# One gathered tile in sixty-five fetched by SyncE, row by row, and ScalarE's square root put ahead of its load issues

## The chip, the cores and the metric

The kernel runs on one core of a Trainium2 chip. A core has five engines with an instruction stream each: TensorE (PE), VectorE (DVE), ScalarE (ACT), GpSimd (POOL) and SyncE (SP), which has no arithmetic on tensors and here only issues DMAs. They share an on-chip memory of 128 partitions (SBUF) and are ordered by semaphores. Sixteen DMA engines move data between it and the device memory (DRAM below); DMAs are issued by SP, ACT and POOL. The metric is the device time of one execution in microseconds (us).

## The reference

One layer of a graph network over 50,000 nodes of 128 features and 25,000 edges of 32 features:

```
h   = max(layernorm(x), 0)                              # 50000 x 128
m   = relu(concat(h[src], h[dst], edge) @ Wm1 + bm1)    # 25000 x 128
m   = relu(m @ Wm2 + bm2)
agg = segment_sum(m, dst, 50000)                        # dst is sorted
u   = relu(concat(h, agg) @ Wu1 + bu1)
out = x + h + (u @ Wu2 + bu2)
```

## The kernel before

**Stage 1** has 49 steps. A step takes 512 edges and 1024 nodes. The rows x[src] and x[dst] of its 512 edges are gathered in eight tiles of 128 rows ("ends", tile `xg`, a ring of four steps), a row to a partition. A gather is one indirect DMA issued by POOL, which reads 128 indices from SBUF (`ends_all`), so there are 392 of them. At most three are outstanding on a counter of issues (`AHEAD`), and the first gather of step s waits until PE has transposed the ends of step s - 4 (`s_tre`), since it writes into their slot.

DVE takes the statistics of the eight tiles of ends (`stat_of_ends`, L455) and of the step's nodes (L446), works out the variance, and waits for ACT, which takes the square root (`root`, L595); then it forms the scale and shift, normalises the ends (`normalise`, L520), and adds x to h of the nodes. ACT normalises the nodes (L600) and does the reads of PSUM with bias and relu. ACT also issues the loads of later nodes and edges (`load_nodes`, `load_edges`; L260, L269) and the stores of both scratch arrays. PE transposes ends and nodes (L713, L722) and does the products. All five streams are written out by hand, in the order in which they stand in the code; nothing schedules them. DVE, ACT and PE run most of their steps in a loop with four steps to an iteration; POOL's 392 gathers stand one after the other.

**Early units.** For the first groups of nodes, which receive most edges, a part of the segment sum is done within stage 1: four edge tiles make a unit, 11 units in all. SP loads a unit's block of scratch into `hu_e` (L331), DVE adds the sum that PE made (`add_early`, L538, at the end of every fourth step from step 7), and SP stores the block (L333) and waits for the store to land before it loads the next. Beside these 22 transfers and its issues at the start, SP does nothing in stage 1. `hu_e` is the first of the four blocks of `xh_i`; the other three are not used before stage 2.

**Stage 2** takes 98 groups of 512 nodes: a one-hot matrix by DVE or ACT, the sum over the edges by PE, the second layer, and the store. POOL splits the messages in a high and a low part there, and SP issues loads and stores.

The lines that matter below: POOL's gathers L360 to L372, DVE's L448 to L456 and L515 to L523, ACT's `body` from L641, SP's early units L326 to L333.

Of the kernel before, what the change touches and what calls it, by code (L numbers as in the profile page):

```python
# [15 lines left out]
P = 128  # L16
# [11 lines left out]
AHEAD = 3  # L28

EARLY = (16, 8, 4, 4, 4, 4, 4)  # L30
GROUP_OF = [g for g, n in enumerate(EARLY) for _ in range(n // 4)]
UNITS = len(GROUP_OF)
assert GROUPS == 2 * STEPS and (NEW - LAST) % 4 == 0
assert 4 + sum(EARLY) == STEPS - 1

# [19 lines left out]
def below(s, k):  # L55

    return not isinstance(s, int) or s < k


def build(nc, x, ends, dst_rows, dst_cols, edge_t, wm1, bm1, wm2, bm2, wu1, bu1, wu2, bu2, out):  # L60
    with ExitStack() as ctx:
# [6 lines left out]
        def sem(name):  # L68
            return ctx.enter_context(nc.semaphore(name))
# [36 lines left out]
        s_xg = [sem(f"ends_gathered{i}") for i in range(4)]  # L106
        s_last = [sem(f"last_ends_gathered{t}") for t in range(8)]
        s_made = sem("gathers_issued")
        s_stat = sem("stat")
# [34 lines left out]
        def load_hu(sp, g, slot):  # L144
            sp.dma_start(hu_i[:, slot, :], hu_d[g]).then_inc(s_ldh[slot], 16)
# [63 lines left out]
        with ExitStack() as one:  # L209
# [72 lines left out]
            def sync_1(sp):  # L282
# [60 lines left out]
                for g in range(4):  # L343
                    load_hu(sp, g, g)
                    load_xh(sp, g, g)
                store_hu(sp, STEPS - 1, (STEPS - 1) % 2)
                store_xh(sp, STEPS - 1, (STEPS - 1) % 2)

            def gpsimd_1(pool, tiles):
                pool.iota(base_i[:], [[0, 1]], base=0, channel_multiplier=W).then_inc(s_cst, 1)  # L350
                pool.iota(up_i, [[1, ET]], base=1, channel_multiplier=0).then_inc(s_cst, 1)
                pool.iota(down_i, [[-1, ET]], base=ET, channel_multiplier=0).then_inc(s_cst, 1)
                pool.iota(node_i, [[1, 4], [4, P]], base=0, channel_multiplier=0).then_inc(s_cst, 1)
                pool.iota(minus_i[:], [[-W, GROUPS]], base=0, channel_multiplier=0).then_inc(s_cst, 1)
# [3 lines left out]
                pool.wait_ge(s_idx, 16)  # L358

                for s in range(STEPS):  # L360
                    slot, use = s % 4, s // 4
                    if s >= 4:
                        pool.wait_ge(s_tre, 2 * (s - 3))
                    for t in range(8):
                        n = 8 * s + t
                        if n >= AHEAD:

                            pool.wait_ge(s_made, n - AHEAD + 1)
                        pool.indirect_dma_start(  # L369
                            xg[:, slot, t, :], None, x,  # L370
                            bass.IndirectOffsetOnAxis(ap=ends_all[:, s, t:t + 1], axis=0), engine_sem=s_made
                            ).then_inc(s_xg[slot] if s < STEPS - 1 else s_last[t], 16)  # L372
# [60 lines left out]
            def vector_1(dve, tiles):  # L433
# [13 lines left out]

                def stat_of_ends(s, slot, use):  # L448

                    if below(s, STEPS - 1):  # L450
                        dve.wait_ge(s_xg[slot], 128 * use + 128)
                    for t in range(8):
                        if not below(s, STEPS - 1):
                            dve.wait_ge(s_last[t], 16)
                        ins = dve.bn_stats(bn[:, (slot + 1) % 2, t, :], xg[:, slot, t, :])  # L455
                    ins.then_inc(s_stat, 1)  # L456
# [57 lines left out]

                def normalise(s, slot):  # L515

                    dve.wait_ge(s_stat, STAT * (s + 2))
                    half = (slot + 1) % 2
                    for t in range(8):
                        ins = dve.tensor_scalar(xg[:, slot, t, :], xg[:, slot, t, :], rstd[:, half, t:t + 1],  # L520
                                                shift[:, half, t:t + 1], ALU.mult, ALU.add)
                        if t % 4 == 3:
                            ins.then_inc(s_zv, 1)  # L523
# [15 lines left out]

                def body(s, slot, use):  # L540
                    prev, after = (slot - 1) % 4, (slot + 1) % 4
# [29 lines left out]
                    if at_least(s, 1):  # L571
                        normalise(s - 1, prev)
                    if not below(s, STEPS - 1):
# [7 lines left out]
                    if below(s, STEPS):  # L581
                        stat_of_ends(s, slot, use)
# [515 lines left out]
```

## Time and profile before

| | us |
|---|---|
| median of three runs | 780.13 (779.27 to 781.43) |
| the profiled execution | 777.58 |
| its span, first to last instruction | 775.8 |
| POOL busy | 540.9 (70%) |
| DVE busy | 684.9 (88%) |
| PE busy | 687.5 (89%) |
| ACT busy | 624.3 (80%) |

The profile is of one execution. Busy time leaves out waits, register work and the issue of DMAs by SP and ACT (these show as SPq and ACTq). A row "A <- B: t, n, m" among the waits says that A's engine was idle t us in n times, m at the longest, until B released it; in a timeline that idle time stands in square brackets. The granted clock of PE was at full speed for nearly all of the span (0.997 in the mean).

### The profile page before, as it was taken

The numbers are of one execution on the slowest core, as the hardware profiler recorded it, in microseconds if no ns is written. First come the engines' busy times: TensorE is split into PE (matmuls) and PEld (weight loads), VectorE is DVE, ScalarE is ACT, GpSimd is POOL, SyncE is SP. The second block draws the span as 40 slices with busy tenths as digits, with TensorE's granted clock in tenths as the row PEclk, the third lists the DMA queues.
The fourth block names the chain that finished last, engine by engine and source line by source line (L and its number), as shares of the span: only waits on it lengthen the run. The fifth ranks groups of instructions, "written<-read, shape, count | busy, mean of one in ns | idle before, by whom it ended". The sixth has DMA issues, their size and how long they took to land.

```text
span 775.8 us, 18396 instructions
## 1 busy us (share of the span) xinstructions
PE 687.5 (89%) x3154; PEld 415.6 (54%) x3155; DVE 684.9 (88%) x2348; ACT 624.3 (80%) x1434; POOL 540.9 (70%) x740
## 2 busy tenths in 40 slices
PE   0398999999999899988998899998999999999997
PEld 0154444444444444444444445444777877776765
DVE  2898999999999999988988999885999999998886
ACT  0587888888888888888888788887878889888885
POOL 7777777777777777777777777763776666555552
PEclk9999999999999999999999999999999999999999
DMA  5565676767676767667676667555779999999998
GB/s 135 141 216 192 218 237 216 241 205 237 216 248 217 231 213 224 207 208 228 220 245 220 213 204 242 194 199 185 248 234 297 321 357 346 349 352 343 362 357 296
DMA packets 102924, 190.34 MB, mean 245 GB/s; under 512 B 15481, under 2 KB 16892, under 8 KB 102896
## 3 DMA queue, kind: packets, MB, share of 16 engines
q1 hardware_dynamic: 49824, 87.46, 33.2%
q10 hardware_dynamic: 40528, 76.89, 27.9%
q0 software_dynamic: 12544, 25.72, 13.2%
q14 instruction: 22, 0.18, 0.1%
q8 instruction: 6, 0.10, 0.0%
HBM read 110.13 MB, written 79.87 MB: 245 GB/s over the span
## 4 chain that ended last, share of the span: by engine, by line
DMA 37%; issue 22%; PE 12%; ACT 10%; DVE 6%; POOL 6%; ACTq 3%; POOLq 3%; SPq 1%; DVEq 0%
DMA xg<-x_in,hu_i 32%; POOL xg L369 4%; ACT dist L952 3%; ACT high L943 3%; DVE xg L520 2%; PE bank L991 2%; PE bank L1025 2%; PE bank L992 2%; POOLq L192 1%; DMA hu_i<-hu_scratch 1%; PE bank L713 1%; PE bank L762 1%; DMA xh_scratch<-xh_o 1%; PE bank L722 1%; ACT u_t L976 1%
## 5 line engine op out<-in xcount | busy, mean ns | idle before, releaser
L369 POOL DMA_INDIRECT xg<-x_in,hu_i x392 | 393.5, 1004 | 120.0 <-DMA xg<-x_in,hu_i 104.5
L859 POOL TENSOR_TENSOR low<-msgs,high 128x128 fp32r<-128x128 f32 x259 | 128.0, 506 | 86.3 <-ACT high L943 83.1
L600 ACT ACTIVATE zn<-xn,shift,rstd 128x128 f32<-128x128 f32 x392 | 160.3, 483 | 1.8 <-DVE shift L497 1.8
L991 PE MATMUL bank<-hot,low 128*128 128x512 f32 x259 | 116.6, 450 | 9.7 <-POOL low L859 4.1
L889 DVE TENSOR_SCALAR hot<-node,dst_f,minus_base 128x512 fp32r<-128x512 f32 x185 | 103.6, 598 | 11.9 <-issue 6.4
L520 DVE TENSOR_SCALAR xg<-xg,rstd,shift 128x128 f32<-128x128 f32 x392 | 106.9, 352 | 0.1
L1025 PEld LDWEIGHTS bank<-w_out,u_t 128*128 128x128 f32 x784 | 99.2, 191 | 13.8 <-issue 6.0
L729 PE MATMUL bank<-ht,w_uh 128*128 128x512 f32 x196 | 104.9, 617 | 1.1 <-ACT ht L619 0.9
L1025 PE MATMUL bank<-w_out,u_t 128*128 128x128 f32 x784 | 105.0, 277 | 0.2 <-ACT u_t L976 0.2
L992 PE MATMUL bank<-hot,high 128*128 128x512 f32 x259 | 102.2, 395 | 0.0
L713 PE MATMUL bank<-ident,xg 128*128 128x128 f32 x392 | 64.8, 289 | 41.7 <-DVE xg L520 41.6
L446 DVE BATCH_NORM_STATS2 bn<-xn 128x6 f32<-128x128 f32 x392 | 94.1, 275 | 0.2
L455 DVE BATCH_NORM_STATS2 bn<-xg 128x6 f32<-128x128 f32 x392 | 80.3, 275 | 14.9 <-DMA xg<-x_in,hu_i 14.5
L713 PEld LDWEIGHTS bank<-ident,xg 128*128 128x128 f32 x392 | 41.9, 142 | 93.0 <-DVE xg L520 92.5
L943 ACT ACTIVATE high<-msgs 128x128 fp32r x259 | 70.0, 298 | 12.8 <-issue 11.0
L722 PE MATMUL bank<-ident,zn 128*128 128x128 f32 x392 | 52.6, 278 | 29.8 <-ACT zn L600 29.8
L912 DVE TENSOR_TENSOR hu_i<-bank,hu_i 128x512 f32<-128x512 f32 x98 | 66.8, 682 | 12.0 <-PE bank L992 9.7
L619 ACT ACTIVATE ht<-bank,b_u 128x512 f32<-128x512 f32 x98 | 66.5, 678 | 11.0 <-PE bank L729 11.0
L991 PEld LDWEIGHTS bank<-hot,low 128*128 128x128 f32 x259 | 48.7, 188 | 44.5 <-issue 19.0
L923 DVE TENSOR_TENSOR xh_o<-bank,xh_i 128x512 f32<-128x512 f32 x98 | 66.5, 679 | 2.1 <-PE bank L1025 1.2
L506 DVE TENSOR_TENSOR xh_o<-zn,xn 128x512 f32<-128x512 f32 x98 | 67.3, 689 | 0.0
L722 PEld LDWEIGHTS bank<-ident,zn 128*128 128x128 f32 x392 | 46.7, 143 | 36.6 <-issue 29.3
(92 smaller groups left out, 1124.7 us busy)
## 6 DMA issues: line engine op xcount, KB each, us to landing
hu_i<-hu_scratch SPq DMA_DIRECT2D x98, 256.0 KB, 4.4
xh_i<-xh_scratch SPq DMA_DIRECT2D x98, 256.0 KB, 4.4
out<-xh_o SPq DMA_DIRECT2D x97, 256.0 KB, 4.4
hu_scratch<-ht ACTq DMA_DIRECT2D x48, 512.0 KB
xh_scratch<-xh_o ACTq DMA_DIRECT2D x48, 512.0 KB
xn<-x_in ACTq DMA_DIRECT2D x44, 512.0 KB, 3.7
xg<-x_in,hu_i POOLq DMA_INDIRECT x392, 2.9
edge<-edge_t_in ACTq DMA_DIRECT2D x45, 64.0 KB
```

What stands on the lines that cost most here:

```text
L369: pool.indirect_dma_start(xg[:, slot, t, :], None, x, bass.IndirectOffsetOnAxis(ap=ends_all[:, s, t:t + 1], axis=0), engine_sem=s_made).th ...
L446: return dve.bn_stats(bn[:, slot % 2, 8 + t, :], xn[:, slot, t, :])
L520: ins = dve.tensor_scalar(xg[:, slot, t, :], xg[:, slot, t, :], rstd[:, half, t:t + 1], shift[:, half, t:t + 1], ALU.mult, ALU.add)
L600: ins = act.activation(zn[:, slot % 2, t - 8, :], xn[:, slot, t - 8, :], ACT.Relu, bias=shift[:, slot % 2, t:t + 1], scale=rstd[:, slot % ...
L713: ins = pe.transpose(p_tr[q][:, j * P:(j + 1) * P], xg[:, slot, 4 * q + j, :], ident[:])
L722: ins = pe.transpose(p_tr[2 + q][:, j * P:(j + 1) * P], zn[:, slot % 2, 4 * q + j, :], ident[:])
L729: pe.matmul(p_hu[:], w_uh[:], ht[:, slot % 2, 2 + n, :], start=True, stop=True).then_inc(s_hus, 1)
L859: return pool.tensor_tensor(low[:, at, :], msgs[:, k, :], high[:, at, :].bitcast(F32), ALU.subtract)
L889: return dve.tensor_scalar(hot[:, at, :], node[:], dst_f[:, bass.ds(k, 1)], minus_base[:, bass.ds(g, 1)], ALU.subtract, ALU.is_equal)
L991: pe.matmul(to, low[:, at, :], hot[:, at, :], start=start, stop=False, skip_group_check=True)
L992: return pe.matmul(to, high[:, at, :], hot[:, at, :], start=False, stop=stop, skip_group_check=True)
L1025: ins = pe.matmul(to[:, j * D:(j + 1) * D], u_t[:, slot % 2, j * P:(j + 1) * P], w_out[:], start=True, stop=True)
```

## The change

Six of the 392 tiles of ends, the eighth tile of steps 7, 15, 23, 31, 39 and 47 (`BY_ROW`), are no longer gathered by POOL. SP loads their 768 indices into a row of SBUF (`row_i`), reads eight at a time into registers, and issues one DMA of one row (512 bytes) for each. The 128 rows of a tile land in a buffer of their own (`far`, in the three unused blocks of `xh_i`); in the other steps with the last ring slot, the eighth tile still is POOL's gather, but into `far` too. DVE waits for these tiles by a semaphore of their own ahead of their statistics, and its loop has eight steps to an iteration so that it knows which semaphore it is. SP's rows stand between the loads and stores of the early units: 128 rows ahead of the first unit, then 96 rows between load and store of one unit and 32 after the load of the next. Before SP loads the first block of `xh` for stage 2 it waits until the ends of step 47 are normalised. On ACT, `root(s)` moves from behind the issues of two loads to ahead of them.

```diff
+BY_ROW = range(7, STEPS - 1, 8)
...
+            far = xh_i[:, 1:4, :].rearrange("p a (b d) -> p (a b) d", d=D)
+            row_i = hu_i[0:1, 1:3, :].rearrange("o a w -> o (a w)")[:, 0:P * len(BY_ROW)].bitcast(I32)
...
-                for half in range(2):
-                    sp.wait_ge(s_sto[half], 64)
-                for unit, g in enumerate(GROUP_OF):
+                sp.dma_start(row_i, row_ends).then_inc(s_rows, 16)
+                row_regs = [sp.alloc_register(f"row{i}") for i in range(8)]
+
+                def fetch_rows(n, rows):
+                    for p in rows[::8]:
+                        sp.load(row_regs, row_i[0:1, n * P + p:n * P + p + 8])
+                        for i, reg in enumerate(row_regs):
+                            sp.dma_start(far[p + i:p + i + 1, 2 * n + 1, :],
+                                         x[bass.ds(sp.snap(reg, min_val=0, max_val=N - 1), 1), :]).then_inc(s_row, 16)
+
+
+                def load_early(unit):
                     if unit:
                         sp.wait_ge(s_est, 16 * unit)
-                    sp.dma_start(hu_e, hu_d[g]).then_inc(s_eld, 16)
+                    sp.dma_start(hu_e, hu_d[GROUP_OF[unit]]).then_inc(s_eld, 16)
+
+                def store_early(unit):
                     sp.wait_ge(s_eadd, unit + 2)
-                    sp.dma_start(hu_d[g], hu_e).then_inc(s_est, 16)
+                    sp.dma_start(hu_d[GROUP_OF[unit]], hu_e).then_inc(s_est, 16)
+
+                sp.wait_ge(s_rows, 16)
+                for n in range(len(BY_ROW)):
+                    if n:
+                        load_early(2 * n - 1)
+                        fetch_rows(n, range(0, 96))
+                        store_early(2 * n - 1)
+                        load_early(2 * n)
+                        fetch_rows(n, range(96, P))
+                    else:
+                        fetch_rows(0, range(P))
+                        for half in range(2):
+                            sp.wait_ge(s_sto[half], 64)
+                        load_early(0)
+
+                    sp.wait_ge(s_row, 16 * P * (n + 1))
+                    store_early(2 * n)
...
                     load_hu(sp, g, g)
+                    if g == 0:
+
+                        sp.wait_ge(s_zv, 2 * (STEPS - 1))
                     load_xh(sp, g, g)
...
                     for t in range(8):
-                        n = 8 * s + t
+                        if t == 7 and s in BY_ROW:
+                            continue
+                        to, landed = xg[:, slot, t, :], s_xg[slot] if s < STEPS - 1 else s_last[t]
+                        if t == 7 and slot == 3:
+                            to, landed = far[:, use, :], s_far
...
+                        elif slot == 3 and t == 7:
+                            if eighth == 3:
+                                dve.wait_ge(s_far, 16 * turn + 16)
+                            else:
+                                dve.wait_ge(s_row, (16 * P) * turn + 16 * P)
+                            of = far[:, use, :]
...
-                run_steps(dve, STEPS + 1, 4, STEPS - 2, 4, body)
+                run_steps(dve, STEPS + 1, 8, STEPS - 2, 8, body)
...
                     prev = (slot - 1) % 4
+                    root(s)
                     if at_least(s, 2) and below(s, STEPS - 2):
                         act.wait_ge(s_xs, 2 * (s - 1))
                         load_nodes(act, s + 2, (slot + 2) % 4)
                     if at_least(s, 3):
                         act.wait_ge(s_m1, s - 2)
                         load_edges(act, s + 1, (slot + 1) % 4)
-                    root(s)
```

SP's stream, from its last table loads to the first early units, before (the names are tiles, `early` the list of early tiles):

```order
L320 DMA early<-early_tiles_scratch 1x16
L320 DMA early<-early_tiles_scratch 1x8
L320 DMA early<-early_tiles_scratch 1x5x4
L331 DMA xh_i<-hu_scratch 128x512
L333 DMA hu_scratch<-xh_i 128x512
```

and after, the first eight rows of the first tile and the beginning of the next eight:

```order
L327 DMA early<-early_tiles_scratch 1x5x4
L333 DMA hu_i<-row_ends_in 1x768
L338 TENSOR_LOAD hu_i
L341 ISA
L340 DMA xh_i<-x_in 1x128
L341 ISA
L340 DMA xh_i<-x_in 1x128
...
L338 TENSOR_LOAD hu_i
L341 ISA
L340 DMA xh_i<-x_in 1x128
```

A row costs SP a fused register operation (ISA) and a DMA, and eight rows a load of registers; the first early unit's load, which stood right behind the table loads, now stands behind 16 such blocks.

ACT's stream at the head of a step in its loop, before:

```order
L260 ISA
L260 DMA xn<-x_in 128x2x512
L647 REGISTER_ALU
L269 ISA
L269 DMA edge<-edge_t_in 32x512
L594 ISA
L595 ACTIVATE sd<-var,eps 128x16
L618 ISA
L619 ACTIVATE ht<-bank,b_u 128x512
```

and after:

```order
L647 ACTIVATE sd<-var,eps 128x16
L697 ISA
L267 ISA
L267 DMA xn<-x_in 128x2x512
L700 REGISTER_ALU
L276 ISA
L276 DMA edge<-edge_t_in 32x512
L670 ISA
L671 ACTIVATE ht<-bank,b_u 128x512
```

The root (`sd<-var`) has moved past two DMA issues and the register work for them; the next ACTIVATE keeps all of them ahead of it.

## Rows read from the trace of the kernel before

**Rows 1.** The page's chain of waits, by line: share of the span.

```profile
DMA xg<-x_in,hu_i 32%; POOL xg L369 4%; ACT dist L952 3%; ACT high L943 3%; DVE xg L520 2%; PE bank L991 2%; PE bank L1025 2%; PE bank L992 2%; POOLq L192 1%; DMA hu_i<-hu_scratch 1%; PE bank L713 1%; PE bank L762 1%; DMA xh_scratch<-xh_o 1%; PE bank L722 1%; ACT u_t L976 1%
```

**Rows 2.** POOL's timeline, first and last gather: start, us, engine, line, tile, count, idle before.

```profile
3.70 1.13 POOL L369 DMA_INDIRECT xg<-x_in,hu_i  x1 [0.95 <-DMA hu_i<-ends_in]
...
515.59 0.94 POOL L369 DMA_INDIRECT xg<-x_in,hu_i  x1 [0.30 <-DMA xg<-x_in,hu_i]
```

**Rows 3.** POOL's waits, whole span: us in total, times, longest.

```profile
POOL xg L369 <- DMA xg<-x_in,hu_i: 104.5, 343, 0.3
...
POOL xg L369 <- PE bank L713: 0.6, 2, 0.3
```

**Rows 4.** DVE's timeline: the add of step 7, steps 20, 24, 29, the last add.

```profile
100.15 0.69 DVE L538 TENSOR_TENSOR xh_i<-bank,xh_i 128x512 f32<-128x512 f32 x1
...
230.65 1.63 DVE L455 BATCH_NORM_STATS2 bn<-xg 128x6 f32<-128x128 f32 x8
...
271.21 1.64 DVE L455 BATCH_NORM_STATS2 bn<-xg 128x6 f32<-128x128 f32 x8
...
322.75 1.65 DVE L455 BATCH_NORM_STATS2 bn<-xg 128x6 f32<-128x128 f32 x8 [1.00 <-DMA xg<-x_in,hu_i]
...
511.55 0.67 DVE L538 TENSOR_TENSOR xh_i<-bank,xh_i 128x512 f32<-128x512 f32 x1
```

**Rows 5.** Waits of stage 1, 60 to 520 us, whole core.

```profile
DVE r L481 <- ACT sd L595: 21.8, 33, 2.1
```

**Rows 6.** Timeline of the head of step 28 on DVE and ACT (ACTq: its issues).

```profile
304.33 0.16 DVE L476 SCALAR_TENSOR_TENSOR var<-pair,sq 128x16 f32<-128x16 f32 x1
...
304.91 0.35 ACTq L269 DMA_DIRECT2D edge<-edge_t_in  x1
...
305.38 0.31 ACT L595 ACTIVATE sd<-var,eps 128x16 f32<-128x16 f32 x1 [0.93 <-DVE var L476]
...
305.73 0.25 DVE L481 RECIPROCAL r<-sd 128x16 f32<-128x16 f32 x1 [0.46 <-ACT sd L595]
```

**Rows 7.** The chain in order of time, end of stage 1: start, us, what.

```profile
484.69 3.99 DMA xg<-x_in,hu_i
...
508.45 0.65 PE bank L713 x4
...
532.67 0.88 PE bank L729 x2
```

**Rows 8.** Stretch of stage 1: busy us of PE, PEld, DVE, ACT, POOL; clock; DMA; GB/s.

```profile
100.00:312.00 212.00, 195.28 (x792) 101.00 (x791) 197.28 (x819) 178.90 (x398) 163.06 (x161) 1.00 0.69 226
```

**Rows 9.** SP's timeline: last table loads; two register-addressed DMAs of stage 2.

```profile
31.20 1.34 SPq L320 DMA_DIRECT2D early<-early_tiles_scratch  x3
...
562.96 0.33 SPq L148 DMA_DIRECT2D xh_i<-xh_scratch  x1
563.49 0.35 SPq L837 DMA_DIRECT2D out<-xh_o  x1
```

**Rows 10.** SP's one-row and small loads by line: duration in ns, least, median, most.

```profile
L314 SPq DMA_DIRECT2D ranges<-ranges_scratch x1: 243/243/243, 29.2 to 29.2; - x1
...
L320 SPq DMA_DIRECT2D early<-early_tiles_scratch x3: 215/254/790, 31.2 to 31.8; - x3
```

**Rows 11.** Register loads by line, eight registers (L192's least: four): ns, least, median, most.

```profile
L192 POOLq TENSOR_LOAD <-ranges x24: 326/566/1137, 542.4 to 762.5; - x24
...
L173 DVEq TENSOR_LOAD <-ranges x1: 852/852/852, 54.0 to 54.0; - x1
```

**Rows 12.** SP's waits for early stores; landing of a small load (count, KB, us).

```profile
SPq L331 <- DMA hu_scratch<-xh_i: 27.0, 10, 4.6
...
b_m<-bm_in SPq DMA_DIRECT2D x2, 0.5 KB, 3.3
```

**Rows 13.** PE's transposes of step 7 ending; POOL's first gather of step 11.

```profile
108.69 0.66 PE L713 MATMUL bank<-ident,xg 128*128 128x128 f32 x4 [0.47 <-DVE xg L520]
...
119.54 0.94 POOL L369 DMA_INDIRECT xg<-x_in,hu_i  x1 [0.31 <-PE bank L713]
```

More of the change, by code:

```diff
@@ L33 @@
 assert GROUPS == 2 * STEPS and (NEW - LAST) % 4 == 0
-assert 4 + sum(EARLY) == STEPS - 1
+assert 4 + sum(EARLY) == STEPS - 1 and UNITS == 2 * len(BY_ROW) - 1
 def run_steps(eng, total, first, last, unroll, body):
@@ L57, in below, with build @@
     return not isinstance(s, int) or s < k
-def build(nc, x, ends, dst_rows, dst_cols, edge_t, wm1, bm1, wm2, bm2, wu1, bu1, wu2, bu2, out):
+def build(nc, x, ends, row_ends, dst_rows, dst_cols, edge_t, wm1, bm1, wm2, bm2, wu1, bu1, wu2, bu2, out):
     with ExitStack() as ctx:
@@ L107, in build @@
         s_last = [sem(f"last_ends_gathered{t}") for t in range(8)]
+        s_far, s_rows, s_row = sem("far_tiles_gathered"), sem("indices_of_rows_loaded"), sem("rows_fetched")
         s_made = sem("gathers_issued")
@@ L358, in gpsimd_1 @@
                 pool.wait_ge(s_idx, 16)
+                n = 0
                 for s in range(STEPS):
@@ L369, in gpsimd_1 @@
                         pool.indirect_dma_start(
-                            xg[:, slot, t, :], None, x,
-                            bass.IndirectOffsetOnAxis(ap=ends_all[:, s, t:t + 1], axis=0), engine_sem=s_made
-                            ).then_inc(s_xg[slot] if s < STEPS - 1 else s_last[t], 16)
+                            to, None, x, bass.IndirectOffsetOnAxis(ap=ends_all[:, s, t:t + 1], axis=0),
+                            engine_sem=s_made).then_inc(landed, 16)
+                        n += 1
                     if s == 0:
@@ L446, in stat_of_nodes, with stat_of_ends @@
                     return dve.bn_stats(bn[:, slot % 2, 8 + t, :], xn[:, slot, t, :])
-                def stat_of_ends(s, slot, use):
+                def stat_of_ends(s, slot, use, eighth, turn):
                     if below(s, STEPS - 1):
-                        dve.wait_ge(s_xg[slot], 128 * use + 128)
+                        dve.wait_ge(s_xg[slot], (112 if slot == 3 else 128) * (use + 1))
                     for t in range(8):
+                        of = xg[:, slot, t, :]
                         if not below(s, STEPS - 1):
                             dve.wait_ge(s_last[t], 16)
-                        ins = dve.bn_stats(bn[:, (slot + 1) % 2, t, :], xg[:, slot, t, :])
+                        elif slot == 3 and t == 7:
[4 more added lines that the diff above has]
+                            of = far[:, use, :]
+                        ins = dve.bn_stats(bn[:, (slot + 1) % 2, t, :], of)
                     ins.then_inc(s_stat, 1)
@@ L513, in add_b_out, with normalise @@
                                       ).then_inc(s_xh, 1)
-                def normalise(s, slot):
+                def normalise(s, slot, use):
                     dve.wait_ge(s_stat, STAT * (s + 2))
@@ L519, in normalise @@
                     for t in range(8):
-                        ins = dve.tensor_scalar(xg[:, slot, t, :], xg[:, slot, t, :], rstd[:, half, t:t + 1],
+                        of = far[:, use, :] if slot == 3 and t == 7 else xg[:, slot, t, :]
+                        ins = dve.tensor_scalar(xg[:, slot, t, :], of, rstd[:, half, t:t + 1],
                                                 shift[:, half, t:t + 1], ALU.mult, ALU.add)
@@ L538, in add_early, with body @@
                     dve.tensor_tensor(hu_e, p_early[:], hu_e, ALU.add).then_inc(s_eadd, 1)
-                def body(s, slot, use):
+                def body(s, eighth, turn):
+                    slot, use = eighth % 4, 2 * turn + eighth // 4
                     prev, after = (slot - 1) % 4, (slot + 1) % 4
@@ L571, in body @@
                     if at_least(s, 1):
-                        normalise(s - 1, prev)
+                        normalise(s - 1, prev, use - (slot == 0))
                     if not below(s, STEPS - 1):
@@ L581, in body @@
                     if below(s, STEPS):
-                        stat_of_ends(s, slot, use)
+                        stat_of_ends(s, slot, use, eighth, turn)
                     if at_least(s, 4) and below(s, STEPS - 1) and slot == 3:
                         add_early(use)
-                run_steps(dve, STEPS + 1, 4, STEPS - 2, 4, body)
+                run_steps(dve, STEPS + 1, 8, STEPS - 2, 8, body)
             def scalar_1(act, tiles):
@@ L1077 @@
     ends = both.reshape(STEPS, 8, P).transpose(2, 0, 1)
+    row_ends = ends[:, list(BY_ROW), 7].T.reshape(1, -1)
     dst_rows = np.pad(dst, (0, pad), mode="edge").reshape(ET // 2, 2, P)
@@ L1086 @@
     arrays = {
-        "x": np.asarray(inputs["x"]), "ends": ends, "dst_rows": dst_rows, "dst_cols": dst_cols, "edge_t": edge_t,
+        "x": np.asarray(inputs["x"]), "ends": ends, "row_ends": row_ends, "dst_rows": dst_rows, "dst_cols": dst_cols, "edge_t": edge_t,
         "wm1": get("Wm1"), "bm1": get("bm1").reshape(D, 1), "wm2": get("Wm2"), "bm2": get("bm2").reshape(D, 1),
```

## The prediction

> **What bounds the kernel now.** I read the page's chain first, then GpSimd's (POOL's) stream, then VectorE's (DVE's) waits, then the end of stage 1. The chain is led by the gathers, 32% of the span [rows 1], and a gather's share is really the time until POOL may issue the next one. POOL issues its first gather at 3.70 us and its 392nd at 515.59 [rows 2]: 511.9 us over 391 intervals is 1.31 us each, 10.47 us for a step of eight. The reader is to see that nothing holds this stream up: the 343 waits before gathers are at most 0.3 us long, and on the ring of four slots (PE's transposes) it waited twice for 0.6 us in all [rows 3]. So POOL's own issue time sets the pace, once the others have caught up with it.
>
> The others catch up at 322.75 us, where DVE first waits 1.00 us for a gather; from 230.65 to 271.21, four steps, DVE ran at 40.56 / 4 = 10.14 us a step and waited for no gather [rows 4]. In that stretch DVE's wait of every step is for the square root on ScalarE (ACT): 21.8 us in 33 waits over stage 1 [rows 5], 0.66 us each. One step shows why [rows 6]: the variance is written by 304.49, ACT is then still issuing the two loads that stand ahead of its root (the second until 305.26), the root runs at 305.38, and DVE takes it up at 305.73 after 0.46 us of waiting.
>
> The end of stage 1 has another limit. The chain takes its last gather at 484.69 us, the 25th gather from the end and so the eighth of step 45, and from the transposes at 508.45 (step 46) it is a row of PE pieces, but for one of ACT, up to 532.67 [rows 7]: in the tail TensorE (PE) works off steps 46 to 48 and waits for nothing that POOL could bring sooner.
>
> **The change part by part.**
>
> *Six gathers less on POOL.* An undisturbed gather takes 0.94 us and 0.30 before the next [rows 2], 1.24; the mean is 1.31, because DVE's operations lengthen some, and their number per step stays. So one gather less is worth 1.24 to 1.31, taken 1.25. The tiles left out are the eighth of steps 7, 15, 23, 31, 39 and 47. Five of them stand before the gather at 484.69 which the chain uses last: 5 x 1.25 = 6.25. The sixth stands behind it, where PE is the limit: 0 to 1.3, taken 0.05 (nearest row: the unbroken PE run). Sum 6.3 us. PE keeps up: in 100 to 312 us it was busy 195.28 of 212 us, 9.34 a step [rows 8], under the new pace of 82.5 / 8 = 10.3 (8 x 10.47 less 1.25).
>
> *Root ahead of two load issues.* The wait of 0.66 us a step goes, so DVE's own pace becomes 10.14 - 0.66 = 9.5 us. Two issues of about 0.4 us [rows 6] now stand between root and the next ACTIVATE; that one started only after loads and root before, so it moves by 0.3 us at most. Worth nothing by itself where POOL is the bound; it gives DVE 0.8 us a step to make good a delay. The loads of nodes are issued 1 us later, for a tile used two steps on: nothing.
>
> *SyncE's (SP's) row fetches.* This is the term on which all hangs: 768 DMAs of one row each, a fused register operation ahead of each, and 96 loads of eight registers. None of it ran before. Per row: a register-addressed DMA on SP starts 0.53 us after the one before, of which 0.33 is that one's own and 0.20 is the next one's register work, with its gaps [rows 9]. The own time of a one-row DMA is bounded by 0.215 and by 0.33 (a load of 128 rows); the one-row load of 784 bytes took 0.243 [rows 9, 10], and I take that: 0.20 + 0.243 = 0.443. Per load of eight registers: 0.566 in the median on POOL, 0.852 on DVE in stage 1 [rows 11]; I take 0.60 and 0.05 of gap. A tile then costs F = 128 x 0.443 + 16 x 0.65 = 56.7 + 10.4 = 67.1 us; bounds 128 x 0.415 + 16 x 0.60 = 62.7 and 128 x 0.53 + 16 x 0.90 = 82.2.
>
> The Trainium skill ("Runtime: NRT & Kernel Launch", section on instruction fetch mechanics) puts a register load at some 200 ns for each register, which speaks against this change: eight would take 1.6 us, F would be an estimated 83.1, and by the formula below the time some 853 us. The median of 0.566 for eight, 71 ns each [rows 11], does not bear that out, for loads from SBUF.
>
> *When the rows are there.* SP has issued the small table loads by 32.54 us [rows 9]; the new load of indices lands about 3 us later (a small load took 3.3) [rows 12], so rows start at 35.6. The first tile is out at 35.6 + 67.1 = 102.7, the load of the first early unit follows, 0.4 to issue and about 3 to land, and DVE's add at the end of step 7 takes 0.7: done at 106.8 instead of 100.84 [rows 4]. So DVE will stall in step 7, some 8.6 us, since its faster pace (four steps of 0.66) would end that add near 98.2; its eighth statistics, the add and all later steps queue behind that wait, and PE behind them. What hides it is POOL's ring: PE had finished step 7's transposes at 109.35 and POOL needed them at 119.5 [rows 13], 10 us later. With one gather less, POOL asks at 118.3, 8.95 us behind 109.35, so the add may end as late as 100.84 + 8.95 = 109.8 without holding POOL up: 3.0 us are left.
>
> Then each tile costs SP F plus what it waits for: the last row to land 1.5 behind its issue (at most the 3.3 of a small load, which would move the end by 9 us and still leave 7), DVE's statistics and add 1.0, two stores at 2.7 us to landing (27.0 in 10) [rows 12] and four issues, 9.5 in all. The period is 76.6 against 82.5 of POOL, so SP gains 6 us per tile and step 47's add could end at 39.7 + F + 5 x (F + 9.5) = 87.2 + 6F = 490, where 512.2 less 6.3, 505.9, is needed [rows 4]. The point from which it matters is F = 69.8; at F = 70.8 the gain is gone, and each further us costs 6.
>
> *The rest.* The unroll of DVE from four to eight steps leaves the work of a step as it is; an added wait on a semaphore in every fourth step is below 0.1 us and lies in DVE's slack. The blocks that hold the fetched tiles are in use longer, so SP waits for step 47's normalisation before the first load of xh for stage 2; that block is used four groups later. The 768 rows are 0.4 MB beside 190 MB.
>
> **Sum.** 6.3 us: the profiled execution of 777.58 us (span 775.8) would take 771.3. The median of the runs shown, 780.13, lies 2.55 above that execution, so the predicted time is 773.8.
>
> **The rivals.**
> SP becomes the bound (slower). One mechanism: the tile's price F above 70.8 us, because a one-row DMA costs nearer to 0.333, or register loads nearer to 0.85. For it: no row shows such a chain on SP; one SP issue of the three small ones took 0.79 us [rows 10]. Against: the others took 0.215 and 0.254. At F = 74 the end is 531 instead of 512.2, 19 us late: 799 us; at the upper bound 82.2 it is 580, 68 late: 848.
> DVE gets no faster (no change). The root may wait elsewhere, since ACT's time is only moved. Then DVE leaves step 7 at 106.8 and needs 40 x 10.14 = 406 us to step 47: 512.4 against 512.2 before, no gain, 780. For it: ACT also waited for the variance in other steps. Against: [rows 6], where the issues end after the variance.
> Part of the stall reaches POOL: rows out some 3 us later than 109.8 allows, the first time only: gain 3.3, 776.8. For it: the 3.0 us of slack rest on three estimates. Against: F may as well be shorter, by up to 4.4.
> More than I count: step 47's gather and shorter disturbed gathers, 8 to 9 us, 771.5.
>
> **How the numbers follow.** A measurement of this kernel tells a change from none at about 0.3%, 2.3 us. Forecast, gain 5 to 8: 0.50. Part of the stall: 0.14. DVE no faster, or F near 70.8: 0.14. SP the bound: 0.16, as 3.7 us, 0.03 for each row, decide. More: 0.06. Faster 0.50 + 0.14 + 0.06 = 0.70, same 0.14, slower 0.16. The range runs from 769.5, inside the case of more, to 782, the upper part of no change: it leaves out SP as the bound (0.16), which at its price cannot be held without 40 us of width, and half of the case of more, 0.19 in all. The likeliest case's own range is 772 to 775.
>
> **What the changed profile would show.** Right: 386 gathers without a break, the last issued near 508; SP's rows 0.41 to 0.46 us apart and its register loads at 0.55 to 0.65; DVE's wait for the root gone, replaced by waits for gathers from step 9 or so on; one wait for rows at step 7, none later; the chain's last gather near 478. Wrong: DVE waiting for rows at steps 15 to 47, or POOL waiting on PE's transposes for microseconds, or SP's rows more than 0.48 us apart.

## The result and the profile after

The changed kernel took 798.06 us in the median of ten runs (789.93 to 799.78), against 780.34 (778.54 to 781.43) for the kernel before: a ratio of 1.0203, 95% interval 1.017 to 1.0237. The forecast of 773.8 us, with its range up to 782.0, was wrong: the rival in which SP becomes the bound came true, at nearly the 799 us it had been given for F = 74. The profiled execution took 797.87 us, its span 796.1.

The page's chain of the changed kernel, by engine and by line. L340 is the DMA of one row, L338 the load of eight registers, L341 the fused register operation ahead of a row:

```profile
SPq 45%; issue 21%; PE 10%; DMA 9%; DVE 6%; ACT 4%; DVEq 2%; POOLq 1%; ACTq 1%; POOL 1%
SPq L340 27%; SPq L338 13%; SPq L341 4%; DMA hu_scratch<-xh_i 4%; PE bank L1043 3%; PE bank L1044 2%; PE bank L1077 2%; DVE hot L941 2%; ACT dist L1004 1%; ACT high L995 1%; DVE hu_i L964 1%; DVE xh_o L975 1%; DMA xh_i<-x_in 1%; POOLq L196 1%; DVEq L196 1%
```

Where gathers led with 32% [rows 1], SP's issues now hold 45%, and no gather is left among the lines. The two lines of SP, each with its count and its duration in ns (least, median, most):

```profile
L338 SPq TENSOR_LOAD <-hu_i x96: 709/793/2233, 34.6 to 526.6; - x96
L340 SPq DMA_DIRECT2D xh_i<-x_in x768: 224/227/760, 35.5 to 531.5; - x192
```

The row costs what it was given (0.227 against 0.243 [rows 10]). The register load does not: 0.79 in the median against 0.60, and more in the mean. The 96 loads took 102.1 us together, 1.06 each; 33 are above 0.9 us. The chain gives their line 13% of 796.1 us.

VectorE's waits of the changed kernel (us in total, times, longest), then its timeline at the eighth tile of steps 7 and 15 and at the last add:

```profile
DVE r L531 <- ACT sd L647: 29.3, 34, 3.9
DVE bn L505 <- DMA xh_i<-x_in: 24.3, 6, 7.8
DVE pair L517 <- issue: 8.6, 3, 3.2
```

```profile
108.63 0.29 DVE L505 BATCH_NORM_STATS2 bn<-xh_i 128x6 f32<-128x128 f32 x1 [7.85 <-DMA xh_i<-x_in]
110.60 0.69 DVE L589 TENSOR_TENSOR xh_i<-bank,xh_i 128x512 f32<-128x512 f32 x1 [1.68 <-DMA xh_i<-hu_scratch]
...
196.79 0.29 DVE L505 BATCH_NORM_STATS2 bn<-xh_i 128x6 f32 x1 [7.15 <-DMA xh_i<-x_in]
...
532.72 0.29 DVE L505 BATCH_NORM_STATS2 bn<-xh_i 128x6 f32<-128x128 f32 x1 [3.01 <-DMA xh_i<-x_in]
532.92 0.68 DVE L589 TENSOR_TENSOR xh_i<-bank,xh_i 128x512 f32<-128x512 f32 x1
```

VectorE waited for rows at each of the six tiles, not at the first alone, and the last add starts at 532.92 where it started at 511.55 [rows 4]: 21.4 us late, which is the growth of the span (796.1 - 775.8 = 20.3) to within some 1 us. Through PE the delay reaches POOL, whose ring now holds it up, and its last of 386 gathers is issued later than the 392nd was [rows 2, 3]:

```profile
POOL xg L412 <- DMA xg<-x_in,hu_i: 101.0, 331, 0.3
POOL xg L412 <- PE bank L765: 17.2, 4, 9.9
...
120.00 0.95 POOL L412 DMA_INDIRECT xg<-x_in,hu_i  x1 [3.01 <-PE bank L765]
...
521.84 0.95 POOL L412 DMA_INDIRECT xg<-x_in,hu_i  x1 [0.30 <-DMA xg<-x_in,hu_i]
```

SP itself waits as predicted: for the early stores' landing as before [rows 12], and little for VectorE.

```profile
SPq L347 <- DMA hu_scratch<-xh_i: 27.2, 10, 3.7
SPq L350 <- DVE xh_i L589: 14.8, 6, 3.6
```

### The profile page after: what moved, and what is told of

It is laid out like the page before. It is cut to its first block, busy times and chain, and to the rows that moved or that the text cites. A ratio compares the mean times of both kernels' runs of the same rounds, so it can differ in the third digit from the quotient of the medians.

```text
span 796.1 us, 20709 instructions
## 1 busy us (share of the span) xinstructions
PE 696.7 (88%) x3154; PEld 424.4 (53%) x3155; DVE 684.7 (86%) x2348; ACT 621.6 (78%) x1434; POOL 531.5 (67%) x734
## 4 chain that ended last, share of the span: by engine, by line
SPq 45%; issue 21%; PE 10%; DMA 9%; DVE 6%; ACT 4%; DVEq 2%; POOLq 1%; ACTq 1%; POOL 1%
SPq L340 27%; SPq L338 13%; SPq L341 4%; DMA hu_scratch<-xh_i 4%; PE bank L1043 3%; PE bank L1044 2%; PE bank L1077 2%; DVE hot L941 2%; ACT dist L1004 1%; ACT high L995 1%; DVE hu_i L964 1%; DVE xh_o L975 1%; DMA xh_i<-x_in 1%; POOLq L196 1%; DVEq L196 1%
## 5 line engine op out<-in xcount | busy, mean ns | idle before, releaser
L412 POOL DMA_INDIRECT xg<-x_in,hu_i x380 | 379.5, 999 | 132.2 <-DMA xg<-x_in,hu_i 101.0
L781 PE MATMUL bank<-ht,w_uh 128*128 128x512 f32 x196 | 111.8, 654 | 34.5 <-ACT ht L671 34.5
L941 DVE TENSOR_SCALAR hot<-node,dst_f,minus_base 128x512 fp32r<-128x512 f32 x185 | 105.3, 606 | 10.4 <-PE bank L1044 5.4
L571 DVE TENSOR_SCALAR xg<-xg,rstd,shift 128x128 f32<-128x128 f32 x380 | 102.5, 351 | 0.1
L781 PEld LDWEIGHTS bank<-ht,w_uh 128*128 128x128 f32 x196 | 34.7, 201 | 94.6 <-issue 94.6
L765 PE MATMUL bank<-ident,xg 128*128 128x128 f32 x392 | 62.9, 287 | 20.5 <-DVE xg L571 19.7
L765 PEld LDWEIGHTS bank<-ident,xg 128*128 128x128 f32 x392 | 43.8, 144 | 67.1 <-DVE xg L571 62.4
L505 DVE BATCH_NORM_STATS2 bn<-xg 128x6 f32<-128x128 f32 x380 | 77.8, 274 | 0.0
```

The costliest lines, as they stand in the source:

```text
L412: pool.indirect_dma_start(to, None, x, bass.IndirectOffsetOnAxis(ap=ends_all[:, s, t:t + 1], axis=0), engine_sem=s_made).then_inc(landed, 16)
L571: ins = dve.tensor_scalar(xg[:, slot, t, :], of, rstd[:, half, t:t + 1], shift[:, half, t:t + 1], ALU.mult, ALU.add)
L765: ins = pe.transpose(p_tr[q][:, j * P:(j + 1) * P], xg[:, slot, 4 * q + j, :], ident[:])
L781: pe.matmul(p_hu[:], w_uh[:], ht[:, slot % 2, 2 + n, :], start=True, stop=True).then_inc(s_hus, 1)
L941: return dve.tensor_scalar(hot[:, at, :], node[:], dst_f[:, bass.ds(k, 1)], minus_base[:, bass.ds(g, 1)], ALU.subtract, ALU.is_equal)
```

## The experiments

The theory was that SP's register loads, some 0.46 us dearer than taken, make a tile cost SP 74 us in place of 67, so that SP's stream sets the pace. Its rivals: that the root moved ahead disturbs ACT, that the eight-step loop of VectorE costs time, or that the row DMAs do.

**The root alone.** In the kernel before, `root(s)` is moved ahead of the two load issues; POOL still gathers all 392 tiles.

```
                     prev = (slot - 1) % 4
+                    root(s)
...
-                    root(s)
```

> The kernel before with the root alone ahead of the two load issues; POOL keeps all 392 gathers. Theory T (POOL's issue time is the bound, and in the changed kernel SP took its place because a register load costs 0.8 us at rest and up to 2.2 us beside ACT's stores): DVE's wait for the root goes from 21.8 us to under 5, its waits for gathers grow by about as much, the time stays at 780 within 1.5. Rival (DVE's own pace is part of the bound): 5 us or more faster, 775 or below.

779.86 us, ratio 0.9981 (0.9966 to 0.9995). VectorE's waits in this kernel:

```profile
DVE bn L455 <- DMA xg<-x_in,hu_i: 27.6, 22, 2.1
DVE r L481 <- ACT sd L595: 17.6, 21, 4.9
```

Before, over the whole span, these were 14.5 us in 13 waits and 26.5 in 37. A part of the wait for the root became a wait for the gather; the rest stayed, far above the 5 us expected. The time fell by some 1.5 us (0.4 to 2.7 by the interval): where POOL sets the pace, the root is worth little.

**Rows for nothing.** One transfer of 128 rows takes the place of a tile's 128 row DMAs and 16 loads of registers. The six tiles so hold other rows than the edges ask for, and what is computed from them is not the reference's.

```
-                    for p in rows[::8]:
-                        sp.load(row_regs, row_i[0:1, n * P + p:n * P + p + 8])
...
+                    if rows[0] == 0:
+                        sp.dma_start(far[:, 2 * n + 1, :], x[n * P:n * P + P, :]).then_inc(s_row, 16)
```

> The changed kernel, in which SP fetches each of the six tiles by one DMA of 128 rows in a block of x in place of 128 rows by their indices (so those six tiles hold other rows). T: SP is free, what is left is the sum of the prediction, 5 x 1.25 us: 773.8, between 772 and 775.5; POOL's last gather near 508. Rival (leaving out gathers buys nothing since POOL is not the bound, or the new unroll or the late load of xh costs it): 779 or more.

769.82 us, ratio 0.9853 (0.9824 to 0.9881). The page's chain by line, VectorE's waits, and POOL's last gather:

```profile
DVE xg L568 7%; ACT zn L649 5%; PE bank L778 3%; DMA xh_scratch<-xh_o 3%; PE bank L1040 3%; PE bank L811 3%; PE bank L784 3%; PE bank L788 3%; PE bank L771 3%; PE bank L1074 3%; PE bank L1041 3%; PE bank L790 2%; PE bank L762 2%; DVE xh_o L559 2%; DVE xh_o L553 2%
...
DVE r L528 <- ACT sd L644: 28.1, 32, 2.1
DVE pair L514 <- issue: 8.2, 3, 2.8
...
506.93 0.94 POOL L409 DMA_INDIRECT xg<-x_in,hu_i  x1 [0.30 <-DMA xg<-x_in,hu_i]
```

Without SP's rows the change gains 11 us, more than the 6.3 forecast, and the time lies below the 772 to 775.5 expected: the last gather is 8.7 us earlier [rows 2], VectorE waits for no gather at all, and the chain is one of VectorE, ACT and PE. VectorE's pace in it, by the starts of one instruction of steps four apart:

```profile
100.62 0.18 DVE L514 TENSOR_TENSOR pair<-bn 128x32 f32<-128x32 f32 x1
...
139.90 0.18 DVE L514 TENSOR_TENSOR pair<-bn 128x32 f32<-128x32 f32 x1
```

39.28 / 4 = 9.82 us a step, where it was 10.14 [rows 4] and 9.5 had been forecast; and its wait for the root has not gone. The head of step 9 shows what it waits for now:

```profile
110.57 0.15 DVE L523 SCALAR_TENSOR_TENSOR var<-pair,sq 128x16 f32<-128x16 f32 x1
...
111.47 0.59 ACT L663 ACTIVATE ht<-bank 128x512 f32<-128x512 f32 x1
...
111.94 0.31 ACT L644 ACTIVATE sd<-var,eps 128x16 f32<-128x16 f32 x1
```

The variance is written by 110.72, and ACT's read of PSUM lasts until 112.06; the root starts with its end. In 31 of the 34 steps from 12 to 45 the operation ahead of the root ended after the variance was there. So it is ACT's arithmetic that the root now waits for, where it had been the issue of loads.

**One register load per tile.** The 128 row DMAs stay; the eight registers are loaded once for a tile, so that the same eight rows are fetched sixteen times.

```
-                        sp.load(row_regs, row_i[0:1, n * P + p:n * P + p + 8])
+                        if p == 0:
+                            sp.load(row_regs, row_i[0:1, n * P + p:n * P + p + 8])
```

> The changed kernel with one load of eight registers for a tile in place of 16, so that the same eight rows are fetched 16 times; all 768 one-row DMAs and their register operations stay. T: a tile's issue falls from 72 to 80 us to about 128 x 0.444 + 1 = 58 us (and 5 us for the early unit inside), SP is no longer the bound: 774, between 772 and 776. Rival (the one-row DMAs themselves, or the wait for landing and the early stores between them, are the bound): 790 or more.

768.01 us, ratio 0.9833 (0.9816 to 0.985), 4 us below the range expected, as the gathers are worth more than the theory took from the forecast. A tile is issued in 57.5 to 62.3 us, the latter with an early store and load inside. SP's load line and its wait for VectorE:

```profile
L339 SPq TENSOR_LOAD <-hu_i x6: 714/723/741, 33.8 to 425.6; - x6
...
SPq L351 <- DVE xh_i L590: 83.4, 6, 17.1
```

With 768 row DMAs and six loads SP is early at every tile, and VectorE waits for no row. So the rows by themselves do not make SP late; with the 90 other loads it is. That it is the loads which were priced too low, and not the rows, is read from the trace of the changed kernel, where each has its own line.

**Rows with the old root.** The changed kernel, with the root back behind the issues.

```
-                    root(s)
...
                         load_edges(act, s + 1, (slot + 1) % 4)
+                    root(s)
```

> The changed kernel with the root back behind the load issues. T: SP's rows set the pace, DVE waits for them at the end of every second unit, so DVE's own pace hardly counts: 796 to 801. Rival (DVE, held up by its rows, needs the faster pace to catch up): 3 us or more above the changed kernel, 802 or more.

796.24 us, ratio 1.018 (1.0151 to 1.0208), against 1.0203 with the root ahead: the intervals overlap. Where SP sets the pace these runs show no effect of the root; the four of them lie between 793.6 and 801.1.

**Rows for nothing, with the old root.** Both edits above together.

> The six tiles come in one transfer of 128 rows each, which hold other rows than the edges ask for, and the root stands behind the issues of loads as before. Theory (root worth some 0.5 us a step once gathers are no longer late): GpSimd's six gathers less give their 6.3 us and VectorE's pace then binds, 773 to 776. Rival (the root is worth nothing, as its wait is traded for others): 769 to 771, the same as with the root ahead (769.8).

776.5 us, ratio 0.9951 (0.9932 to 0.997), half a us above the theory's range and far from the rival's: 3.9 us gained. VectorE waits 38.4 us in 45 waits for the root here, and for no gather:

```profile
DVE r L528 <- ACT sd L644: 38.4, 45, 4.0
```

The two parts need one another. Root alone 1.5 us, gathers alone 3.9, both 11: each removes one of two waits that end close together, and the one left over keeps most of the time. One thing is mixed in: both kernels with fewer gathers have the eight-step loop and its three waits (8.1 and 8.2 us), the root alone has not, and no run has the six gathers left out with the old loop.

**Indices in another partition.** The table of indices stands in partition 96 instead of 0.

```
-            row_i = hu_i[0:1, 1:3, :].rearrange("o a w -> o (a w)")[:, 0:P * len(BY_ROW)].bitcast(I32)
+            row_i = hu_i[96:97, 1:3, :].rearrange("o a w -> o (a w)")[:, 0:P * len(BY_ROW)].bitcast(I32)
```

> The changed kernel with the table of row indices in partition 96 in place of partition 0. Theory (the stores' reads of SBUF slow SyncE's register loads wherever the indices stand): register loads keep a mean of 1.06 us, every second one above 1 us, and the time stays at 796 to 800. Rival (partition 0's own port is the crowded one): the loads fall to about 0.8 us in the mean, a tile to 71 us, and the time to 780 to 786.

One execution: 791.73 us.

```profile
L338 SPq TENSOR_LOAD <-hu_i x96: 690/789/2142, 33.7 to 521.1; - x96
```

The mean is 0.99 and 29 loads are above 0.9 us, against 1.06 and 33. The rival, a crowded port of partition 0, had 0.8: it falls. The time lies between the two ranges expected, 796 to 800 and 780 to 786, and within the changed kernel's own ten runs. The small difference need not come from the partition: the changed kernel with the old root, its indices in partition 0, has a mean of 1.02 and 31 loads above 0.9.

**Stores twice.** In the changed kernel the slow loads have a place in the step. SP's loads in the chain (start, us) and ACT's issues of its two scratch stores (start, us):

```profile
65.79 0.79 SPq L338
...
70.23 1.42 SPq L338
...
75.05 0.78 SPq L338
...
79.41 1.12 SPq L338
...
83.93 0.78 SPq L338
...
88.70 2.12 SPq L338
```

```profile
67.83 0.41 ACTq L281 DMA_DIRECT2D hu_scratch<-ht  x1
68.34 0.43 ACTq L286 DMA_DIRECT2D xh_scratch<-xh_o  x1
...
76.82 0.40 ACTq L281 DMA_DIRECT2D hu_scratch<-ht  x1
77.32 0.43 ACTq L286 DMA_DIRECT2D xh_scratch<-xh_o  x1
...
87.06 0.41 ACTq L281 DMA_DIRECT2D hu_scratch<-ht  x1
87.56 0.42 ACTq L286 DMA_DIRECT2D xh_scratch<-xh_o  x1
```

The loads at 70.23, 79.41 and 88.70 begin 1 to 2 us after a pair of stores and take 1.12 to 2.12; the ones in between take 0.78. All 96 follow this: the 33 that began 0.25 to 2.7 us behind the first store of a pair took 0.95 to 2.23 us, and none of the other 63 took more than 0.84. To see whether the stores are the cause, each was issued a second time to a copy that nothing reads:

```
+                eng.dma_start(hu_c[bass.ds(2 * s, 2)].rearrange("g p f -> p g f"), ht[:, half, 2:4]
+                              ).then_inc(s_sto[half], 16)
...
+                eng.dma_start(xh_c[bass.ds(2 * s, 2)].rearrange("g p f -> p g f"), xh_o[:, half]
+                              ).then_inc(s_sto[half], 16)
```

> The changed kernel, with each of ScalarE's two stores of a step issued a second time to a copy in DRAM that nothing reads, so twice the bytes leave SBUF. Theory (the stores slow SyncE's register loads while they move): the loads that fall 0.7 to about 6 us after the stores' issue take over 1 us, some 50 of 96 in place of 33 above 0.9 us, their mean goes from 1.06 to 1.3 us or more, a tile's issue from 76 to 81 by some 4 to 5 us, and the time to 820 or above. Rival (the loads are slow at that point of the step for another reason, as PE's or ScalarE's work there): the loads keep a mean of 1.0 to 1.1 us and the time rises by under 8 us.

One execution: 870.26 us.

```profile
L344 SPq TENSOR_LOAD <-hu_i x96: 691/801/2739, 32.4 to 592.4; - x96
```

The mean went from 1.06 to 1.20 us, between the two theories' figures, and 38 loads are above 0.9, not 50. The time, 870 us where 820 or above was expected, says nothing here: ACT now waited for its own copies (the chain has 23.4% of transfers into one of them), so the whole step became longer, and fewer loads fall into it than the theory had counted. Where the slow loads stand says more. The stretch behind the first store in which every load is slow now runs from 0.5 to 5.8 us: all 36 loads in it took 1.01 us or more, and two of the other 60 were above 0.9 (both 0.93). Twice the stores, twice the stretch (5.3 us against 2.5): a fixed place in the step does not explain that; the stores do, or something that lasts as long as they. By what they hold the loads up, and why in the next kernels some loads away from them are slow too, stays open.

**Head rows ahead.** The same rows from the same indices, in another order on SP. SP goes on to the first 32 rows of the next tile before it waits for a tile's landing, the add and the store; 16 rows stand between an early store and the load that waits for it; and the first tile's first 16 rows are issued in SP's waits before 35 us.

```
+HEAD = 32
...
-                    sp.wait_ge(s_row, 16 * P * (n + 1))
+                    sp.wait_ge(s_row, 16 * (P - HEAD) * (n + 1))
                     store_early(2 * n)
+                    if n + 1 < len(BY_ROW):
+                        fetch_rows(n + 1, range(HEAD, HEAD + 16))
+                        load_early(2 * n + 1)
+                        fetch_rows(n + 1, range(HEAD + 16, HEAD + 56))
+                        store_early(2 * n + 1)
+                        fetch_rows(n + 1, range(HEAD + 56, HEAD + 72))
+                        load_early(2 * n + 2)
+                        fetch_rows(n + 1, range(HEAD + 72, P))
+                        next_head(n + 1)
```

> The same six tiles row by row, from the same indices, but SyncE goes on to the first 32 rows of the next tile before it waits for the landing of a tile, for VectorE's add and for the store; 16 rows stand between each store of early aggregates and the load that follows it; and the first 16 rows of the first tile are issued in SyncE's waits ahead of 35.5 us. Theory (the 2 us above VectorE's pace are SyncE's rows plus the hand-over between tiles): a tile costs SyncE 128 x 0.444 + 16 x 1.06 = 74 us and two stores and loads some 2 us more, 76 in all against VectorE's 76 a turn of eight steps, and the first tile ends some 13 us earlier, ahead of VectorE; so VectorE waits for rows under 2 us a tile and the time falls to 769 to 774. Rival (rows and register loads alone are too slow, since the loads slow further when SyncE never rests): the stalls stay at 3 us a tile or more and the time is 785 or above.

771.22 us, ratio 0.9891 (0.9866 to 0.9915): faster than both kernels, with all the rows that the edges ask for. Its load line, VectorE's waits (none for rows among them) and SP's for VectorE:

```profile
L296 SPq TENSOR_LOAD <-hu_i x96: 688/786/1927, 9.5 to 484.5; - x96
...
DVE r L544 <- ACT sd L660: 26.1, 33, 2.1
...
DVE pair L530 <- issue: 8.3, 3, 2.9
...
SPq L355 <- DVE xh_i L602: 15.3, 1, 15.3
...
SPq L356 <- DVE xh_i L602: 12.8, 3, 7.3
```

The loads are nearly as dear as in the changed kernel (0.95 in the mean; 12 of the 30 slow ones began more than 2.7 us behind the first store of a pair). What went is most of the hand-over between tiles: from the last row of one to the first of the next SP issued no row for 5.5 to 7.6 us in the changed kernel, and for 1.0 to 2.7 here. And the first tile is out at 95.6 us in place of 107.6.

**Head rows ahead, first tile late.** The same without the 16 rows ahead of 35 us.

```
-                fetch_rows(0, range(0, 8))
...
-                fetch_rows(0, range(8, 16))
...
-                fetch_rows(0, range(16, P))
+                fetch_rows(0, range(P))
```

> The kernel with head rows ahead, but the first tile's rows all start at 35 us as in the changed kernel. Theory (VectorE's loop has nothing left that absorbs a stall once GpSimd is not late): the first tile ends at 107 to 108 us, VectorE waits 6 to 8 us for it at step 7, and that comes to the end whole: 777 to 779. Rival (the stall is taken up by the waits that follow): 771 to 773, as with the early rows (771.2).

780.41 us, ratio 0.9993 (0.9972 to 1.0014). VectorE waits for rows once, at step 7:

```profile
107.24 0.29 DVE L516 BATCH_NORM_STATS2 bn<-xh_i 128x6 f32<-128x128 f32 x1 [5.33 <-DMA xh_i<-x_in]
108.77 0.69 DVE L600 TENSOR_TENSOR xh_i<-bank,xh_i 128x512 f32<-128x512 f32 x1 [1.24 <-DMA xh_i<-hu_scratch]
```

This one stall of 5.33 + 1.24 us, after which the add is 7.7 us later than with the early rows (101.03 there), costs 9.2 us at the end, more than the theory's 6 to 8: the whole gain of the change. Nothing downstream makes it good. POOL is hardly held up (4.1 us for PE in five waits), but VectorE, 7.8 us behind at the start of step 8 (109.4 against 101.6), is 10.1 behind at the end of step 47 (513.9 against 503.8).

**No loop on VectorE.** Head rows ahead, with VectorE's steps written out.

```
-                run_steps(dve, STEPS + 1, 8, STEPS - 2, 8, body)
+                for s in range(STEPS + 1):
+                    body(s, s % 8, s // 8)
```

> The same as the kernel with head rows ahead, with VectorE's steps written out one after the other and no loop. Theory (the three waits of about 3 us, 8.6 us in all, that VectorE shows for nothing at the turns of its eight-step loop come from the jump back in a loop of twice the instructions): they go, and the time is 3 to 8 us below the kernel with the loop. Rival (they are only slack: PE or ScalarE set the pace there, or straight code is fetched just as late): the same time within 2 us, with the waits gone or spread.

768.65 us, ratio 0.9856 (0.9826 to 0.9885). VectorE's waits:

```profile
DVE r L544 <- ACT sd L661: 17.2, 22, 2.0
DVE bn L518 <- DMA xg<-x_in,hu_i: 13.1, 11, 2.3
```

The three waits of 8.3 us ahead of `pair` are gone, and 13.1 us of waits for gathers have come in their place: VectorE is back at POOL's pace. The median is 2.6 us lower, just under the 3 us expected at least, and the intervals overlap a little, so the gain is likely and not certain. Of the kernels that fetch every row asked for, it is the fastest here.

## Why the prediction was wrong, step by step

*POOL bounds the kernel before.* Right as far as it went, but not alone: VectorE with the root behind the issues stands close behind it, as the root alone (1.5 us) and the gathers alone (3.9) show.

*Six gathers less are worth 6.3 us.* Mis-sized. With the rows for nothing the last gather moved by 8.7 us, 1.44 for each of the six, and the time by 11. The mean interval is 1.31 there as before, so six intervals of it are 7.9, and the rest is a stream that ran a little faster; whether the sixth gather counted is not shown by itself. This error alone would have put the time below the forecast.

*Root ahead of two issues.* "Worth nothing by itself" held: 1.5 us. "The wait of 0.66 us a step goes" did not: with the rows for nothing VectorE still waits 28.1 us for the root, in 32 waits, and its pace is 9.82, half of the gain forecast. That ACT's time is only moved, the reason given for the rival of no change, is thus half true: the root went from behind the issues to the end of ACT's last read of PSUM. What the sum lacked is that six gathers less can only be taken by a VectorE that is faster: with the old root they bring 3.9 us.

*SP's rows: F = 67.1 us.* This is the step that failed, by one of its two terms. The rows were right: 0.444 us from one to the next in the mean of the trace, against 0.443. The loads were not: 16 x 1.06 = 17.0 us against 10.4. A load with its eight rows took 4.654 us in the mean where nothing else stood between, so F = 16 x 4.654 = 74.5, beyond the 70.8 from which the gain is gone. The first tile was issued in 72.1 us, from 35.5 to 107.6. Of the 6.6 us by which the loads were taken too low, some 4.5 are the loads beside the stores: at the 0.78 us that the others took, 16 of them are 12.5, and F would have been near 70, at the edge of 69.8 from which it matters.

The price of 0.60 had been taken near POOL's 0.566 [rows 11]. That was the cheapest of four rows of the same line; the others had medians of 0.68 to 1.05 us:

```profile
L192 DVEq TENSOR_LOAD <-ranges x24: 350/890/1551, 539.4 to 760.8; - x24
L192 ACTq TENSOR_LOAD <-ranges x24: 445/680/1505, 541.3 to 761.3; - x24
L192 PEldq TENSOR_LOAD <-ranges x24: 338/1050/1444, 543.2 to 763.4; - x24
```

In stage 1, where SP's loads lie, three loads of eight registers took 0.747 (ACT), 0.779 (PE) and 0.852 (VectorE), and the dearest stood as the upper bound. That bound, 0.90 with its gap, lies below the mean of 1.06, which PE's median of 1.05 came near.

The rule of the Trainium skill ("Runtime: NRT & Kernel Launch", section on instruction fetch mechanics), some 200 ns for each register, had been weighed and set aside. The trace gives 793 / 8 = 99 ns in the median, 133 in the mean and 279 in the slowest load. So the Trainium skill's figure is too high for these loads from SBUF, but for the slowest, and it was right in its direction, against this change.

*The end of step 47's add at 87.2 + 6F.* The formula held. With F = 74.5 it gives 534.2; the add ended at 533.6. The hand-over of 9.5 us was also right: the first rows of tiles 0 and 5 are issued at 35.5 and 455.6 us, 84.0 a tile, so 9.5 beside F.

*The stall at step 7.* Forecast 8.6 us, measured 7.85 and 1.68 more for the early load. The add ended at 111.3 instead of 106.8, beyond the 109.8 that the ring allowed, and POOL waited for PE's transposes; the first such wait is 3.01 us at 120.00. The slack that the forecast counted on was smaller still: it let VectorE win back 0.8 us a step on POOL's 10.3, but at 9.82 and with the loop's three waits of nearly 3 us VectorE needs (40 x 9.82 + 8) / 40 = 10.0 and wins back hardly 0.3. This is a second step that failed, apart from F: the kernel with head rows ahead and a late first tile, in which no later tile is late, has its add done at 109.46 us, inside the 109.8, and loses all that the change can gain. What hides a stall is not the ring but spare time of VectorE, and it had next to none. By an estimate from these runs, at the forecast's own F the add would have ended at 106.8 instead of 100.7 (rows for nothing), some 6 us of the 11 would have gone, and the time would have come near 776: inside the range, by two errors that cancel.

*The rest.* "The unroll from four to eight steps leaves the work of a step as it is" was wrong in time: the loop's three turns back (at steps 16, 24 and 32) cost VectorE about 3 us each, which no kernel with the four-step loop shows (the root alone: none above 0.2 us).

The chance of 0.16 for SP as the bound was low for a term where 3.7 us decided and the bounds of F lay 20 us apart.

## What to carry to other kernels

An engine that issues nothing but DMAs is not free: before work is given to it, price its whole stream, register loads and hand-overs included, against the period in which it is wanted, and look for the price of a load in the same stage of the trace, in all rows that have one and not in the cheapest. When the stream is near its period, its order matters as well as its length: 32 rows issued ahead of a wait, and 16 in SP's early idle time, turned 2% of loss into 1% of gain. Two edits that each remove one of two nearly equal waits should be priced together, since either alone shows little.

## What the runs showed of the hardware

A load of eight registers on SP took 0.71 to 0.84 us in 63 of 96 cases in the changed kernel, and 0.95 to 2.23 in the 33 that began 0.25 to 2.7 us behind the issue of ACT's pair of 512 KB stores from SBUF. Moving the indices to another partition changed little (a mean of 0.99), and doubling the stores lengthened this stretch to 5.3 us and the mean from 1.06 to 1.20; what exactly is shared stays open.

A row DMA with an address from a register is issued every 0.42 us on SP in the median, of which 0.227 is its own. A gather takes as long beside 768 of them as without (999 ns in the mean in the changed kernel, 1001 with the rows for nothing).

VectorE's loop of eight steps turns back three times, and each time VectorE waits 2.6 to 3.2 us for nothing that the profile names, ahead of the same instruction; written out without a loop, these waits go. A rule of the Trainium skill ("Runtime: NRT & Kernel Launch", section on instruction fetch mechanics) would make it so: a taken branch to an instruction outside the window of two pages that the engine holds waits for a fetch. The runs agree with it, but none changed the loop's length by itself.

In the changed kernel the granted clock of TensorE from 100 to 312 us was 0.94 in the mean, while PE was busy 181.03 of 212 us; before it was 1.00 at 195.28 [rows 8]. It stood at 0.50, the lower of its two levels (1.2 and 2.4 GHz), from 107.6 to 117.8, 196.3 to 210.0 and 288.5 to 291.9 us, and at the higher one else. The first of these stretches goes with VectorE's stall at step 7, which left PE without a matmul from 104.77 to 114.29 us; two matmuls (L781) then took 2.05 us, and two of the same line 1.02 at 117.83, with the clock up again. How much of the whole time the lower clock costs beside the stalls, no run separates:

```profile
100.00:312.00 212.00, 181.03 (x715) 94.70 (x713) 177.59 (x742) 160.75 (x358) 151.57 (x154) 0.94 0.63 207
```
